# The softmax denominators of attention: a reciprocal on VectorE, or Ln and Exp on ScalarE

**Trace summary.** The page is one execution under the profiler, slowest core; times in us unless marked ns, Lnnn a source line. Parts: engine busy times, 40 slices in busy tenths (PEclk is TensorE's granted clock), DMA queues, the critical chain, the costliest instruction groups (busy, mean ns, idle before and its releaser), DMA issues. The chain is left out here.

```text
span 8193.5 us, 58370 instructions; the slowest of 8 cores (8112.0 to 8193.5 us)
## 1 busy us (share of the span) xinstructions
PE 4632.4 (57%) x19542; PEld 1599.9 (20%) x19720; DVE 3377.1 (41%) x5122; ACT 2026.3 (25%) x2400; POOL 68.5 (1%) x110
## 2 busy tenths in 40 slices
PE   3445553598456666663334455535984566666633
PEld 1011111243321122110110111112433211231101
DVE  4544336445532233324445444363455322333344
ACT  0123441000033332442101233510000333324421
POOL 0000000000000000000000000000000000000000
PEclk8566776798667777786565667767986677767765
DMA  2000000120100000002120000001201000000021
GB/s 63 6 0 0 0 0 0 32 42 11 17 9 0 0 15 2 0 0 41 36 70 5 0 0 0 0 0 32 42 11 17 9 0 0 15 2 0 0 41 47
DMA packets 66640, 116.93 MB, mean 14 GB/s; under 512 B 15258, under 2 KB 21660, under 8 KB 66352
## 3 DMA queue, kind: packets, MB, share of 16 engines
q0 software_dynamic: 42656, 77.21, 5.7%
q1 hardware_dynamic: 23696, 35.98, 1.4%
HBM read 173.60 MB, written 16.78 MB: 23 GB/s over the span
## 5 line engine op out<-in xcount | busy, mean ns | idle before, releaser
L718 ACT ACTIVATE pool<-ps,ev 128x1024 bf16<-128x1024 f32 x1408 | 1514.7, 1112 | 423.2 <-PE ps L699 411.2
L671 PE MATMUL ps<-pool 128*65 128x512 bf16 x3328 | 1184.2, 442 | 570.5 <-ACT pool L718 245.4
L595 DVE RECIPROCAL rows<-ps 1x1024 bf16<-1x1024 f32 x128 | 839.0, 6555 | 1370.2 <-PE ps L671 1370.2
L1189 PE MATMUL ps<-pool 128*128 128x512 bf16 x4014 | 883.9, 380 | 41.6 <-DMA pool<-L_ffn_expert_w 37.4
L699 PE MATMUL ps<-pool 64*128 64x512 bf16 x3328 | 752.1, 464 | 0.0
L1201 DVE SCALAR_TENSOR_TENSOR xres<-ps,s,xres 128x512 f32<-128x512 f32 x512 | 384.6, 751 | 539.5 <-PE ps L1189 539.5
L603 PE MATMUL ps<-rows,ones_bf 1*64 1x512 bf16 x128 | 76.9, 601 | 871.7 <-DVE rows L595 871.7
L1189 PEld LDWEIGHTS ps<-pool 128*128 128x128 bf16 x4096 | 401.7, 98 | 523.2 <-issue 43.0
L316 PE MATMUL ps<-id_bf,sbf 128*128 128x128 bf16 x1024 | 127.1, 303 | 640.3 <-DVE sbf L282 433.9
L671 PEld LDWEIGHTS ps<-pool 128*65 128x65 bf16 x3328 | 256.0, 118 | 1138.8 <-issue 1138.8
L615 ACT COPY ev<-ps 64x1024 f32<-64x1024 f32 x128 | 128.9, 1007 | 1122.4 <-PE ps L609 1122.4
(11 more groups left out here) (268 smaller groups left out, 4086.7 us busy)
## 6 DMA issues: line engine op xcount, KB each, us to landing
pool<-L_ffn_expert_w POOLq DMA_DIRECT2D x16, 2048.0 KB, 14.5
xres<-x SPq DMA_DIRECT2D x2, 8192.0 KB, 37.2
out<-xres SPq DMA_DIRECT2D x2, 8192.0 KB, 28.1
pool<-L_attn_W_qkv POOLq DMA_DIRECT2D x48, 256.0 KB, 3.5
pool<-L_attn_W_o POOLq DMA_DIRECT2D x4, 1024.0 KB, 7.9
pool<-L_attn_W_out POOLq DMA_DIRECT2D x16, 256.0 KB, 3.5
pool<-L_ffn_Wq POOLq DMA_DIRECT2D x2, 2048.0 KB, 17.5
pool<-L_ffn_Wk POOLq DMA_DIRECT2D x2, 2048.0 KB, 29.1
```

The lines of the kernel that those rows point to most:

```text
L595: return e.reciprocal(dst, srcp)
L671: slot=slot, first=first, last=last: e.matmul(B.bank(cbnk, p0=0, p1=65), v_slice(hp, kt, head), B.pl("attn", slot * 512, 512), start=first ...
L718: lambda e, bA=bA: e.activation(B.pl("attn", bA * 512, 1024), B.psum_t.ap()[:, bA * 512:(bA + 2) * 512], AF.Exp, bias=fm_col(ev, negcol), ...
L1189: lambda e, e_=e_, tt=tt, nh=nh, c=c, bnk=bnk: e.matmul(B.bank(bnk), B.pl("xnt", c * 2048 + tt * 128, 128), B.pl("ew", (e_ % 2) * 8192 + c ...
```

**Starting point.**

| what | value |
|---|---|
| measured time, median of 2 | 8283.57 us (8280.47 to 8286.66) |
| profiled execution, its own time | 8195.0 us |
| profiled execution, span of the slowest core | 8193.5 us |
| TensorE matmul busy | 4632.4 us (57%) |
| VectorE busy | 3377.1 us (41%) |
| ScalarE busy | 2026.3 us (25%) |
| TensorE's mean granted clock on that core | 0.720 |

**Computes.**

```python
scores = jnp.einsum('bqhd,bkhd->bhqk', Q, K) / math.sqrt(D_K)
scores = jnp.where(causal, scores, -jnp.inf)          # layer 0 only
attn = jax.nn.softmax(scores, axis=-1)
out = jnp.einsum('bhqk,bkhd->bqhd', attn, V).reshape(Bx, Sx, N_HEADS * D_K)
```

**Change tried.** In the epilogue, the one VectorE reciprocal of the row of denominators becomes two ScalarE activations: Ln from PSUM into a float32 row in SBUF, then Exp with scale -1 into the bf16 row that the reciprocal wrote before. Exp waits for Ln, and the broadcast matmul waits for Exp under the old mark.

```diff
-            def _recip(e, dst, srcp):
-                with em.nc.allow_low_precision(reason="bf16 recipZ bcast"):
-                    return e.reciprocal(dst, srcp)
-            em.op("vector",
-                  lambda e: _recip(e, B.rows.ap()[64:65, 0:1024],
-                                   B.psum_t.ap()[64:65, 2048:3072]),
-                  inc=f"{p}_recip", waits=(ctxe,))
+            em.op("scalar",
+                  lambda e: e.activation(ev[64:65, 0:1024],
+                                         B.psum_t.ap()[64:65, 2048:3072],
+                                         AF.Ln, bias=0.0, scale=1.0),
+                  inc=f"{p}_lnz", waits=(ctxe,))
+            em.op("scalar",
+                  lambda e: e.activation(B.rows.ap()[64:65, 0:1024],
+                                         ev[64:65, 0:1024], AF.Exp,
+                                         bias=0.0, scale=-1.0),
+                  inc=f"{p}_recip", waits=(f"{p}_lnz",))
```

**Estimate beforehand.** The prediction put TensorE's wait for VectorE's reciprocal on the path in all 128 epilogues: 8284 - 538 (shorter wait) - 100 (better clock) = about 7645 us, range 7480 to 7770.

**After the run.** The edit saved 7.4% of the run time.

The kernel after takes 7746.39 us in the median of 13 runs (7608.11 to 7940.65), the kernel before 8288.43 us in the median of 10. In many of these runs, the profiled execution of 7716.72 us among them (there on die 1), the cores of one die had a lower TensorE clock than those of the other; the ratio leaves such runs out. It is **0.9261, 95% interval 0.9167 to 0.9355**, so the change takes off 7.4%, about 612 us of 8288 (interval 535 to 690 us). All rows of the kernel after are from core 0, on die 0.

The account below looks back on a forecast made before the run.

Parts of the forecast that it names:

- The first term: Wait before the broadcast matmul: two activations at 1.112 us replace the 6.555 us reciprocal, saving 4.20 us times 128, 538 us.
- No table load per epilogue: At the new Ln and Exp on ScalarE: no added table loads; two of 1.283 us per epilogue would cut the gain to 210 us.
- The second term: After each epilogue's wait: a higher TensorE clock saves up to 2 us per epilogue, counted as 100 us in all.
- a stall of 2.6 us may leave the clock up: TensorE after the epilogue's wait: the shorter stall may avoid some 10 us at granted clock 0.50.
- up to 2 us: Estimated saving per epilogue if TensorE's clock stays up, since ScalarE waits 0.42 us before each exponential at the low clock.
- The way to a slower kernel: Frequent idling holds the clock at 0.50 through whole head pairs, costing up to 590 us, ending near 8335 us; slower: 0.01.

**Why the prediction was right, and where its sum was off.**

The forecast was about 7645 us, and faster by over 2% at 0.96. The kernel takes 0.9261 (0.9167 to 0.9355) of the time before, which is 7676 us of 8288, or 7746 us in the median of all runs; both lie in the range of 7480 to 7770 us. It was right in direction and size, and in the mechanism that gives nearly all of the gain; the second, smaller mechanism did not come about.

**The main cause is the length of the wait in front of the broadcast matmul.** VectorE's reciprocal of 1024 sums on one partition took 6.555 us, while TensorE stood still for it; Ln and Exp take 1.014 + 1.052 us. TensorE's wait fell from 6.81 to 2.43 us in 128 epilogues, 560.6 us, while the median span of die 0 (cores 0 to 3) fell by 566.8 us. With Ln run five times, so that ScalarE holds TensorE up for 6.87 us, the kernel takes 1.0009 (0.9962 to 1.0055) of the time before: the wait alone, with no reciprocal on VectorE, costs the whole gain. With a VectorE copy in place of the reciprocal (the inversion left out) the wait is 1.48 us and the ratio 0.9127 (0.9033 to 0.9220): the time follows the length of the wait, whichever engine holds TensorE up.

**The first term, 538 us from the shorter wait, was mis-sized a little: it measured 560.6 us.** Both activations had been charged with the 1.112 us of an exponential over 128 partitions. They took 1.014 and 1.052 us, which is 128 x 0.158 = 20 us less.

**"No table load per epilogue" held.** The 4 loads of 1.283 us at the other Ln are still 4, and the new lines have none.

**The second term, 100 us from a better clock, is the step that failed.** It rested on "a stall of 2.6 us may leave the clock up". The stall became 2.43 us, and on core 0 32 of the 128 broadcasts, all in layer 1, did find the clock at 1.00, where none had before. But a matmul some 3.7 us later in the same epilogue took its low-clock 600 ns in all 128. In the one epilogue read in detail the clock was 0.50 for nine microseconds after the wait, and the mean of layer 1 went from 0.77 and 0.75 to 0.78 only. The four attention stretches of that core (two layers, two sequences, each from its first to its last broadcast) lost 536.6 us, and the shorter waits in them account for 543 us, so nothing is left for the clock. The price itself had been judged well: with unused matmuls that keep TensorE busy through the waits of layer 1's epilogues, its clock rose to 0.88, and the two stretches of layer 1 lost another 121.7 us, 1.96 us per epilogue where "up to 2 us" had been said. The gain was there to be had, but not by shortening one wait among several. In the epilogue read, TensorE stands still 2.51 us for the broadcast, and then twice more, 1.73 us and 0.95 us, for VectorE's products and copy. Which of these waits brings the clock down was not tested one by one. The Trainium skill describes the pattern in "TensorE: Matmul & The Clock Gate", section "HAM oscillation — how this bites in real kernels": a loop in which TensorE waits 3 to 5 us for data in every pass goes back to the low clock in every pass. This trace agrees with the pattern, with 0.50 after the epilogue and 1.00 for the rest of the pair, but here it comes with waits that are each shorter than the page's.

**The way to a slower kernel did not come about.** It had the clock stay at 0.50 through whole head pairs. Around the epilogue read in layer 1 the rest of the pair runs at 1.00, as before, and ScalarE's 1408 exponentials waited for TensorE 404.5 us in all on core 0, where they had waited 408.2 us on the same core.

The two errors, 22.6 us too little and 100 us too much, partly cancel. The forecast gain of 638 us lies 26 us above the 612 us of the ratio and 71 us above the 566.8 us of die 0, so its coming so near owes something to luck: the ratio's interval is wide, and one of the two terms did not happen. What the measured ratio has beyond the wait (612 against 560.6 us) is inside its interval of 535 to 690 us, and die 0 shows only 6 us of it; that remainder is open.

**What to carry to other kernels.**

Where a row of sums on a single partition is inverted between two dependent steps, read the mean duration of that one instruction and how often another engine's idle time ends on it: 871.7 us of waits before, less the 311.1 us that its replacement left, gave 560.6 us, within 1.1% of the 566.8 us by which die 0's span fell. The reciprocal was only 10% of the span and VectorE 41% busy; neither share would have told this. Two quick operations in a chain, on an engine that idles there, beat one slow one here (2.07 us against 6.555). Do not count on a gain from TensorE's clock where one wait of several is shortened: shortening the longest of three moved the mean of layer 1 by 0.01 to 0.03, filling all three by 0.10. Whether filling fewer would do is open.

**What the runs showed that was not expected.**

A VectorE reciprocal of 1024 elements of one partition takes 6.555 us, and a VectorE copy of the same row, from PSUM to bf16 as well, 1.222 us: 5.4 times less. The Trainium skill, in "VectorE: DVE Perf Modes", section "First, the fixed hardware budget", says that the reciprocal is an iterative division with a repeat count of 8, without a price for it; the run with the copy shows that the operation costs this, not the single partition or PSUM.

Matmuls that compute nothing made a kernel faster. 15 of them in each epilogue of layer 1 took 124.7 us off the median span of die 0 (7592.9 to 7468.2 us), with the granted clock of these stretches at 0.88 where it was 0.78. The measured ratios, 0.9219 with them and 0.9261 without, have overlapping intervals, so this rests on the profiles. Layer 0, which has no such matmuls, kept its time there.
